# State space stage: another order of ScalarE's first steps, two scan inputs moved to VectorE, softplus and silu intermediates in PSUM

### What is the reference?

```python
h = h + _L1_attn_ref(_layernorm(h, axis=-1), ...)   # then a ternary MLP

def _L1_attn_ref(x_in, W_in, W_x, W_dt, b_dt, A_log, D_param, W_out, ln_g, ln_b):
    xz = x_in @ W_in
    x, z = (xz[..., :D], xz[..., D:])
    proj = x @ W_x
    delta_raw = proj[..., :D]
    B_ssm = proj[..., D:D + N]
    C_ssm = proj[..., D + N:]
    delta = jax.nn.softplus(delta_raw @ W_dt + b_dt)
    A = -jnp.exp(A_log)
    dA = jnp.exp(jnp.einsum('bld,dn->bldn', delta, A))
    dBx = jnp.einsum('bld,bln->bldn', delta * x, B_ssm)
    def step(h, inp):
        dA_t, dBx_t, C_t = inp
        h = dA_t * h + dBx_t
        y_t = jnp.einsum('bdn,bn->bd', h, C_t)
        return (h, y_t)
    _, ys = jax.lax.scan(step, h0, xs)
    y = jnp.moveaxis(ys, 0, 1) + x * D_param
    y = y * jax.nn.silu(z) @ W_out
    res = y + x_in
    ...                                              # layer norm with ln_g, ln_b
```

### What was edited?

ScalarE takes the first two squares before it copies the B and C rows, and VectorE takes the rest of that copy after two steps of the series. On the odd cores u1 is projected after the first spread rows of B instead of before them. Units 0, 1 and 8 of each half (odd cores) get their scan input from VectorE, which reads B in PSUM; before it was units 7 and 15. The exp(-|u|) and the running product of the second half's softplus, and the silu intermediates of both halves, move from SBUF to PSUM. The steps of the second softplus (from unit 4 to 6), of its x product (6 to 8), of z and of silu stand at other units.

```diff
--- before.py
+++ after.py
@@ -1343,8 +1343,7 @@
     ln_b, sq_at = area(at, [E])
     n_sq = len(LOG1P)
     squares, at = area(sq_at, [KC, n_sq, L])
-    z_e, z_at = area(sq_at, [KC, L])
-    z_one, _ = area(z_at, [KC, L])
+    z_e, _ = area(sq_at, [KC, L])
     bc_rest, at = area(at, [L], parts=BC_ROWS)
     bc_parts, at = area(at, [L], BF16, parts=BC_ROWS)
     bc_mid, at = area(at, [L], BF16, parts=BC_ROWS)
@@ -1387,7 +1386,7 @@
 
     def pooled(u):
         carried, _, i = units[u]
-        return i % 8 != 7 if carried else i % 2 == (0 if first_out else 1)
+        return i not in (0, 1, 8) if carried else i % 2 == (0 if first_out else 1)
 
     by_pool = [u for u in range(len(units)) if pooled(u)]
     by_dve = [u for u in range(len(units)) if not pooled(u)]
@@ -1444,8 +1443,17 @@
 
     HOME = dict(u0=0, bc=1024, x0=2048 if first_out else 512, u1=3072, x1=2048 if first_out else 3584,
                 z0=3584, z1=3072 if first_out else 3584)
-    leading = ["u0", "bc", "x0", "x1", "u1"] if first_out else ["u0", "bc", "x0", "u1"]
-    during = {8: "z0", 10: "z1"} if first_out else {1: "x1", 8: "z0", 10: "z1"}
+    leading, following = (["u0", "bc", "x0", "x1"], ["u1"]) if first_out else (["u0", "bc", "x0", "u1"], [])
+    during = {8: "z0", 10: "z1"} if first_out else {1: "x1", 9: "z0", 14: "z1"}
+    X1_AT, Z_AT = 1, (12, 13) if first_out else (12, 17)
+    EXP_AT, SOFTPLUS_AT, DX_AT = (1, 6, 8) if first_out else (2, 7, 9)
+    ONE_AT, INVERT_AT, SILU_AT = ((12, 13), (16, 17), (18, 19)) if first_out else ((11, 16), (14, 19), (13, 18))
+    tail_at = 3072 if first_out else 3584
+    series = psum[:, tail_at:tail_at + tokens]
+    z_one = [psum[:, at:at + n_out] for at in ((3584, 3072) if first_out else (3584, 3584))]
     pick = w["picks"]
 
     with stage(signal, "mamba", "in_full", "u_taken", "x_taken", "z_taken", "abs_done", "neg_exp", "squared", "z_exp",
@@ -1456,7 +1464,7 @@
              z_one_done, z_ln, z_inv, z_done, d_full, bc_high, bc_rested, bc_mid_done, bc_low_in,
              bc_ready, b_full, b_kept, b_used, c_full, c_kept, decayed, pool_input, scan_done,
              hc_done, hc_last, y_done, y_kept, ln_in, chain):
-        kinds = [*leading, *during.values()]
+        kinds = [*leading, *following, *during.values()]
 
         def first_col(kind):
             return first_out if kind[0] == "z" else 0
@@ -1474,12 +1482,10 @@
                 c = int(kind[1]) if kind != "bc" else 0
                 if kind == "x1" and first_out:
                     pe.wait_ge(x_taken, 1)
-                elif kind == "z0" and not first_out:
-                    pe.wait_ge(x_taken, 2)
-                elif kind[0] == "z" and first_out:
-                    pe.wait_ge(u_taken, 2)
+                elif kind == "z0" or kind == "z1" and first_out:
+                    pe.wait_ge(d_full, 3)
                 elif kind == "z1":
-                    pe.wait_ge(z_taken, 1)
+                    pe.wait_ge(z_done, 1)
                 weights, a = {"z": (w["win"], E + c * P), "x": (w["win"], c * P), "b": (w["wub"], 0),
                               "u": (w["wu"], c * P)}[kind[0]]
                 rows = BC_ROWS if kind == "bc" else P
@@ -1526,8 +1532,8 @@
                     pe.wait_ge(hc_last, 1)
                 if u == n_carried:
                     pe.wait_ge(u_taken, 2)
-                if c == 1 and i == 0:
-                    pe.wait_ge(z_taken, 2)
+                if i == 0 and (c == 1 or first_out):
+                    pe.wait_ge(z_done, KC)
                 for n, at in pieces(u):
                     last = pe.matmul(sum_banks[c][:, 0:n_out], w["ident"][:, :], states_of(u)[:, at],
                                      start=n == 0, stop=n == NS - 1)
@@ -1538,6 +1544,9 @@
             AHEAD, BEHIND = 2, 3
             n_rep = 0
             for u in range(-AHEAD, len(units)):
+                if u == 0:
+                    for kind in following:
+                        project(kind)
                 if u >= 0 and u in during:
                     project(during[u])
                 if u + AHEAD < len(units) and u + AHEAD in rep_units:
@@ -1559,7 +1568,11 @@
             def take_exp(c):
 
                 act.wait_ge(abs_done, c + 1)
-                act.activation(e_in[:, c, cols], e_in[:, c, cols], ACT.Exp, scale=-1.0).then_inc(neg_exp, 1)
+                if c:
+                    act.wait_ge(x_taken, 2)
+                    act.wait_ge(u_taken, 2)
+                act.activation(series if c else e_in[:, c, cols], e_in[:, c, cols], ACT.Exp, scale=-1.0)\
+                   .then_inc(neg_exp, 1)
 
             def take_u(c):
                 act.activation(dx[:, c, cols], product(act, f"u{c}"), ACT.Identity, bias=w["bdt"][:, c:c + 1])\
@@ -1572,8 +1585,8 @@
             def take_squares(c, which):
                 act.wait_ge(neg_exp, c + 1)
                 for i in which:
-                    act.activation(squares[:, c, i, cols], e_in[:, c, cols], ACT.Square, scale=LOG1P_SCALE,
-                                   bias=w["shifts"][:, i:i + 1]).then_inc(squared, 1)
+                    act.activation(squares[:, c, i, cols], series if c else e_in[:, c, cols], ACT.Square,
+                                   scale=LOG1P_SCALE, bias=w["shifts"][:, i:i + 1]).then_inc(squared, 1)
 
             def take_z(c):
                 src = product(act, f"z{c}")
@@ -1584,7 +1597,7 @@
             def invert(c):
 
                 act.wait_ge(z_one_done, c + 1)
-                act.activation(z_e[:, c, out_cols], z_one[:, c, out_cols], ACT.Ln).then_inc(z_ln, 1)
+                act.activation(z_e[:, c, out_cols], z_one[c], ACT.Ln).then_inc(z_ln, 1)
                 act.wait_ge(z_ln, c + 1)
                 act.activation(z_e[:, c, out_cols], z_e[:, c, out_cols], ACT.Exp, scale=-1.0).then_inc(z_inv, 1)
 
@@ -1614,48 +1627,61 @@
 
             take_abs(0)
             take_exp(0)
+            take_squares(0, range(2))
             act.activation(bc_parts[:, cols], product(act, "bc", BC_ROWS), ACT.Copy).then_inc(bc_high, 1)
-            take_squares(0, range(n_sq))
+            take_squares(0, range(2, n_sq))
             take_u(0)
             act.wait_ge(bc_rested, 1)
             act.activation(bc_parts[middle, cols], bc_rest[middle, cols], ACT.Copy).then_inc(bc_ready, 1)
-            if "x1" in leading:
-                take_x1()
-            take_abs(1)
+            if not first_out:
+                take_abs(1)
             keep_b(0)
             for u in range(len(units)):
                 decays(u)
                 if u == 0:
-                    take_exp(1)
+                    if "x1" in leading:
+                        take_x1()
+                    if first_out:
+                        take_abs(1)
                     take_u(1)
                 keep_b(u + 1)
                 keep_c(u)
-                if u < n_sq:
-                    take_squares(1, [u])
-                if u in during and during[u] == "x1":
+                if u == EXP_AT:
+                    take_exp(1)
+                if EXP_AT <= u < EXP_AT + n_sq:
+                    take_squares(1, [u - EXP_AT])
+                if u == X1_AT and "x1" not in leading:
                     take_x1()
-                elif u in during:
-                    take_z(int(during[u][1]))
-                if u in (14, 15):
-                    invert(u - 14)
+                if u in Z_AT:
+                    take_z(Z_AT.index(u))
+                if u in INVERT_AT:
+                    invert(INVERT_AT.index(u))
 
         @block.vector
         def _(dve):
             step = Chain(dve, chain)
 
+            def rest_of_bc():
+                dve.wait_ge(bc_high, 1)
+                dve.tensor_tensor(bc_rest[:, cols], product(dve, "bc", BC_ROWS), bc_parts[:, cols], ALU.subtract)\
+                   .then_inc(bc_rested, 1)
             def softplus(c):
 
                 for i, (_, extra) in enumerate(LOG1P):
-                    dve.wait_ge(squared, n_sq * c + i + 1)
-                    step(dve.scalar_tensor_tensor(out=delta[:, c, cols], in0=squares[:, c, i, cols],
-                                                  scalar=LOG1P_SCALE ** 2 * extra,
-                                                  in1=delta[:, c, cols] if i else e_in[:, c, cols],
+                    dve.wait_ge(squared, n_sq * (c + 1) if c else i + 1)
+                    sum_in = series if c else delta[:, 0, cols] if i else e_in[:, 0, cols]
+                    step(dve.scalar_tensor_tensor(out=series if c else delta[:, 0, cols], in0=squares[:, c, i, cols],
+                                                  scalar=LOG1P_SCALE ** 2 * extra, in1=sum_in,
                                                   op0=ALU.add, op1=ALU.mult))
                     if not c and i == 1:
+                        rest_of_bc()
+                    elif not c and i == 2:
                         dve.tensor_copy(xs[:, 0, cols], product(dve, "x0")).then_inc(x_taken, 1)
                 dve.wait_ge(u_taken, c + 1)
```

(25 more changed lines are left out.)

### What did one profiled run look like?

One profiled execution on the slowest core, in us unless ns is written; L12 is line 12 of the kernel. 1 busy time (PEld: TensorE's weight loads), 2 busy tenths in 40 slices (PEclk: granted clock), 3 DMA queues, 4 the chain that ended last, 5 costly groups with the idle time before them and its releaser, 6 DMA issues. The chain is left out here.

```text
span 420.1 us, 4418 instructions; the slowest of 8 cores (408.7 to 420.1 us)
## 1 busy us (share of the span) xinstructions
PE 266.8 (64%) x1434; PEld 147.1 (35%) x1434; DVE 260.3 (62%) x569; ACT 173.9 (41%) x340; POOL 188.0 (45%) x135
## 2 busy tenths in 40 slices
PE   0882073099677687688899689994386332018637
PEld 0571031053132332243334356883143020017526
DVE  0739014067979778768845270299724799999740
ACT  1085015044143363274597433222245848369011
POOL 0802050119999999991000215140012739668302
PEclk9997568588589699799999999999578555555868
DMA  6997833876730007603000000000000000000000
GB/s 139 324 241 88 225 79 118 208 158 145 167 70 0 0 19 134 206 33 117 1 2 2 2 1 0 2 1 0 0 25 2 0 0 1 0 0 1 2 1 12
DMA packets 17204, 26.49 MB, mean 63 GB/s; under 512 B 6316, under 2 KB 13020, under 8 KB 16660
## 3 DMA queue, kind: packets, MB, share of 16 engines
q1 hardware_dynamic: 16084, 22.79, 23.0%
q10 hardware_dynamic: 1088, 3.33, 2.6%
HBM read 21.61 MB, written 4.56 MB: 62 GB/s over the span
## 5 line engine op out<-in xcount | busy, mean ns | idle before, releaser
L1225 DVE CUSTOM_DVE_ANT_0 psum<-psum,bias_q 128x640 f32<-128x640 f32 x80 | 65.4, 837 | 35.8 <-PE psum L231 35.4
L1322 ACT ACTIVATE arena<-psum 128x640 f32<-128x640 f32 x60 | 40.9, 703 | 40.6 <-DVE psum L1243 37.0
L231 PE MATMUL psum<-arena 114*128 114x512 bf16 (+1 forms) x160 | 39.2, 341 | 21.3 <-DMA arena<-qk_dram 16.8
L1436 POOL TENSOR_TENSOR bias_k<-bias_q,arena 128x512 f32<-128x512 f32 x28 | 35.9, 1301 | 21.9 <-ACT bias_q L1608 17.0
L1169 PE MATMUL psum<-arena 114*128 114x128 bf16 (+3 forms) x152 | 35.4, 303 | 14.9 <-ACT arena L1322 10.8
L1495 PE MATMUL psum<-arena,picks 96*128 96x128 bf16 (+1 forms) x58 | 15.3, 388 | 44.8 <-DVE bias_k L1436 31.8
L1717 DVE TENSOR_TENSOR_SCAN late<-psum,bias_k 128x512 f32<-128x512 f32 x32 | 37.2, 1206 | 7.8 <-POOL bias_k L1436 7.7
L1243 DVE TENSOR_TENSOR psum<-psum,bias_k 128x384 f32<-128x384 f32 (+1 forms) x60 | 31.3, 527 | 15.3 <-PE psum L1169 15.3
L1602 ACT ACTIVATE psum<-arena,a_rep 128x512 f32<-128x512 f32 (+1 forms) x64 | 32.3, 531 | 17.9 <-DVE late L1717 17.0
L1191 PE MATMUL psum<-arena 128*32 128x512 f32 (+1 forms) x240 | 30.7, 467 | 0.9 <-ACT y_ft L1322 0.9
L213 POOL TENSOR_TENSOR arena<-arena 128x384 f32<-128x384 f32 (+2 forms) x24 | 15.9, 664 | 34.1 <-ACT arena L206 33.8
(11 more groups left out here) (163 smaller groups left out, 605.8 us busy)
## 6 DMA issues: line engine op xcount, KB each, us to landing
bias_q<-skew_q SPq DMA_DIRECT2D x16, 192.0 KB, 4.9
bias_k<-skew_k SPq DMA_DIRECT2D x16, 144.0 KB, 5.7
arena<-in_x SPq DMA_DIRECT2D x4, 512.0 KB, 14.6
qk_dram<-arena SPq DMA_DIRECT2D x4, 480.0 KB, 7.7
arena<-qk_dram SPq DMA_DIRECT2D x8, 240.0 KB
arena<-qk_dram SPq DMA_DIRECT2D x8, 160.0 KB
wfc<-in_wfc ACTq DMA_DIRECT2D x1, 1024.0 KB, 14.9
wpj<-in_wpj ACTq DMA_DIRECT2D x1, 1024.0 KB, 17.9
```

The source lines that it names most:

```text
L231: last = pe.matmul(out[:, a:min(a + 512, n)], lhsT, rhs[:, a:min(a + 512, n)], start=start, stop=stop)
L1225: dve.tensor_tensor_reduce(out=slot(e)[:, 0:L], in0=slot(e)[:, 0:L], in1=bias_q[:, w0:w0 + L], scale=1.0, scalar=LOWEST, op0=ALU.add, op1= ...
L1322: act.activation(probs[n % NP][:, 0:tokens], slot(e)[:, 0:tokens], ACT.Exp).then_inc(exp_done, 1)
L1436: return eng.tensor_tensor(scan_input(u), b, x, ALU.mult)
```

### What were the times without the change?

| | us |
|---|---|
| median of 3 runs (lowest to highest) | 421.91 (420.48 to 423.03) |
| the profiled execution | 421.94 |
| its span on the slowest core | 420.1 |
| spans of the odd cores | 417.3 to 420.1 |
| spans of the even cores | 408.7 to 412.6 |
| VectorE busy in the span | 260.3 (62%) |
| ScalarE busy | 173.9 (41%) |
| GpSimd busy | 188.0 (45%) |

### What did the forecast say?

The prediction took VectorE to bound the state space on the slowest cores. Opening, softplus and silu summed to 0.7 - 2.2 - 3.2 = -4.7 us, giving 417.4 us, within 414.8 to 420.4.

### Did it help?

Run time went down by 1.4%.

| | before | after |
|---|---|---|
| median, us (all runs of the first comparison) | 422.22 | 417.03 |
| ratio of the undisturbed runs (95% interval) | | 0.9858 (0.9817 to 0.9900) |
| span of the profiled execution, slowest core | 420.1 | 414.0 |
| spans of the odd cores | 417.3 to 420.1 | 410.9 to 414.0 |
| spans of the even cores | 408.7 to 412.6 | 401.2 to 406.8 |

The ratio stands for some 6 us (1.42% of 422.22). One run of the changed kernel, at 428.27 us, was disturbed on one die; the ratio leaves it out, the median does not.

What follows compares the result with a forecast made beforehand.

Steps and rivals of the forecast that it cites:

- Softplus: Second half's softplus: four steps fall from 5.78 us to 0.9 us each, 3.6 in all, 2.2 us gained.
- Silu: Silu steps in the state space: three hits from meeting GpSimd (1.39 and 1.24 against 0.27 us) fall away, 3.2 us gained.
- All of it: The 3.2 us silu gain counts fully, as VectorE is busy 39.56 of 39.70 us from 338.8 to 378.5 us.
- The opening: Before the series: six scans and two inputs done by 335.2 us, against 334.5 for six scans before, 0.7 us lost.
- The course: Early scans: first near 322 us instead of 324.93, second near 325.7, the next at ScalarE's pace of 1.8 us.
- The two terms of the placement: Second half's softplus and silu in the state space: gains of 2.2 us and 3.2 us.
- the even cores end well below: Cores other than the slowest: they end some 9 us earlier and set nothing.

### Why was the prediction right, and where a step missed?

The main cause of the gain is the placement: it took some 5.5 us out of VectorE's work in the state space, 2.4 in softplus and 3.1 in silu. With the second softplus and silu in PSUM and the order of steps on the odd cores (the ones that set the time) as before, the kernel took 415.98 us, 0.9874 of the kernel before (0.9828 to 0.9920); the full change gave 0.9858 (0.9817 to 0.9900). With both intermediates returned to SBUF and the new order kept, it took 420.62 us, 0.9956 of before.

The mechanism is contention between VectorE and GpSimd in SBUF. In the kernel before, four softplus steps with all operands in SBUF took 5.78 us while GpSimd multiplied, and 3.40 us once the running product lay in PSUM. When VectorE took over all scan inputs of the image tokens, so that GpSimd had nothing to do there, the same steps with all operands in SBUF took 3.37 us. GpSimd pays as well: in the kernel with both intermediates back in SBUF, three of its products beside these steps took 4.87 us, against 1.26 us for one alone. One input moved to PSUM is enough. The squares, the other input of each softplus step, stayed in SBUF. Where the result goes made no difference: on an even core the last silu step of a half, 512 columns wide, took 1.63 us beside GpSimd with all operands in SBUF, and 0.69 us beside GpSimd in the changed kernel, where one input lies in PSUM and the result still goes to SBUF. The Trainium skill, SBUF — State Buffer, section "Who interferes with whom", says that a VectorE instruction with two SBUF inputs contends with a GpSimd instruction that reads SBUF, and that one with at most one SBUF input, outside what the page calls the "2-port perf modes", does not. These durations agree with that rule.

Point by point:

- **Softplus was predicted to gain 2.2 us.** It gained 2.4: the estimate of 0.9 us a step, scaled from a 0.68 us step of 512 columns with one operand in PSUM, was 0.85 measured.
- **Silu was predicted to gain 3.2 us**, as three of its six steps met GpSimd. The six fell from 4.84 to 1.73 us, a gain of 3.1.
- **All of it was said to lie on the path**, as VectorE was busy 39.56 of 39.70 us from the end of the second half's softplus to the first text scan. It did: this middle of the state space stage shrank from 40.4 to 34.9 us, which is 3.1 us of silu, 2.25 us of two scans that now run earlier, and 0.1 us more.
- **The opening (from the start of the stage to the second half's softplus) was predicted to lose 0.7 us. This step missed.** Its four scans took 28.4 us before, and six in the old pace would have needed 28.4 + 2.25 = 30.6 us; the new opening took 29.6 to 30.4 us, a gain of 0.2 to 1.0 us. The course was as forecast: an early first scan, a second one that waits for its decay, a third 2.5 us after it, then one scan each 1.8 us. The sum was not. With its own second scan at 325.7 us, four steps of 1.8 us and 1.2 us for the last scan, six scans end at 334.1 us, not at the 335.2 that the prediction named, and 334.1 is 0.4 us earlier than the 334.5 of before; counted from the start of the stage it is 30.3 us, where 29.6 to 30.4 were measured. Of the 1.1 us between them the prediction says nothing; the two scan inputs that VectorE took over (0.69 us each) do not fill them, since the trace has both ahead of the first scan, where VectorE had idled 5.4 us before. Of the four odd cores, the two with the shorter opening granted TensorE 0.79 of its full clock in it, the other two 0.72, and the projection of x1 took 2.43 us on the former against 4.12.
- **The end of the stage was not in the sum.** VectorE's last wait for TensorE's sum over the states was 2.55 to 2.75 us on all four odd cores before. After, it was 1.26 us on two and 2.6 to 2.8 on the other two. On the first two the last 16 matmuls took 2.05 us at a granted clock of 1.00 (2.4 GHz); on the others, and before, 3.35 to 3.6 us at a mean of 0.53 to 0.58, so for the most part at the lower level (1.2 GHz). It is worth 1.3 to 1.5 us where it falls. What brings the clock up there stays open.

The forecast was 4.7 us, 417.4 us in time; some 6 us were measured. That the median of 417.03 us comes so close to the forecast is partly luck: the ratio of 0.9858 stands for 416.2 us. The state space stage itself, from its input to VectorE's last step, shrank from 95.2 to between 87.9 and 88.7 us on the odd cores. In the profiled execution of the changed kernel it began 0.5 us later than before, and the work behind it took the same 21 us. The two terms of the placement, 5.4 us, were sized within 0.2 us each; what was too low was the opening (by 0.9 to 1.7 us) and the missing end (0 to 1.4 us on the odd cores). That the even cores end well below was right as well: 401.2 to 406.8 us. It held because the placement relieved them too. With both intermediates in SBUF under the new order they ended at 414.2 to 419.4 us, and one of them was the slowest core there and in one of nine further runs of that kernel.

In the time of the whole kernel nothing measurable is left of the new order beside the placement: the kernel with the old order on its odd cores and the new placement has a stage of 87.4 to 88.4 us, the full change one of 87.9 to 88.7, against 95.2 before. In the former the opening is the old one (28.2 to 28.6 us for four scans), softplus gives 2.4 us, the middle 3.0 us, and the end 1.4 us and more on all four cores. Up to the end of the middle the full change is 0.3 to 1.4 us ahead of it (68.7 to 69.5 us against 69.8 to 70.1), and the end takes that back, where the clock rose on all four cores of the one and on two of the other. By itself, without PSUM, the order did gain 3.0 us of stage (95.2 to 92.2): 1.4 us at the end, where the clock rose on all four cores, 0.9 in the opening and 0.7 in the middle. The six silu steps gave 1.0 us (3.83 against 4.84), as one of them slid to a moment at which GpSimd idles. That part is the same cost avoided in a second way, and cannot be had twice.

One such meeting is left. The product of the first half's result with silu, 128 columns with both inputs in SBUF, stands after the first text scans and takes 1.25 to 1.46 us on all four odd cores, before as after. With the placement alone it fell between two operations of GpSimd on one core and took 0.29 us; that core's end of the stage took 17.25 us, the others' 18.4. The same placement would be worth about 1.2 us there; this is an estimate from these two durations, and no run tried it.

These rows carry this. First VectorE and GpSimd in the changed kernel, on its slowest core:

```profile
357.80 0.29 DVE L1701 SCALAR_TENSOR_TENSOR arena<-psum,arena 128x128 f32<-128x128 f32 x1
...
385.13 1.46 DVE L1711 TENSOR_TENSOR arena<-arena 128x128 f32<-128x128 f32 x1
```

```profile
357.42 1.26 POOL L1435 TENSOR_TENSOR bias_k<-bias_q,arena 128x512 f32<-128x512 f32 x1 [1.45 <-DVE late L1742]
...
383.95 2.48 POOL L1440 TENSOR_TENSOR bias_q<-bias_q,late 128x512 f32<-128x512 f32 x2
```

Then the last silu step of a half on an even core (core 0), in the kernel before and, below it, in the changed one. The second row of each pair is what GpSimd did beside it:

```profile
327.94 1.63 DVE L1676 SCALAR_TENSOR_TENSOR arena<-arena 128x512 f32<-128x512 f32 x1
325.65 3.38 POOL L1441 TENSOR_TENSOR bias_q<-bias_q 128x512 f32<-128x512 f32 x2
```

```profile
313.32 0.69 DVE L1701 SCALAR_TENSOR_TENSOR arena<-psum,arena 128x512 f32<-128x512 f32 x1
312.75 1.26 POOL L1440 TENSOR_TENSOR bias_q<-bias_q 128x512 f32<-128x512 f32 x1
```

Last the same step of an odd core, with all operands in SBUF and GpSimd idle:

```profile
361.03 0.29 DVE L1702 SCALAR_TENSOR_TENSOR arena<-arena 128x128 f32<-128x128 f32 x1
```

With one input in PSUM the step takes 0.29 us inside a product of GpSimd (357.42 to 358.68 us), as it does in SBUF with GpSimd idle. The product at 385.13 us, with both inputs in SBUF, takes 1.46 us and ends only when GpSimd's second operation has ended.

### What carries over to other kernels?

Where VectorE is the limit and GpSimd works beside it, look for VectorE steps whose mean exceeds that of the same shape elsewhere in the trace (here 1.4 us against 0.85, and 1.39 against 0.27), and move one of their two SBUF inputs to free PSUM. Price a reordering after that, not before: part of what it seems to give can be the same contention avoided. Give equal care to the cores that do not set the time: with both intermediates in SBUF under the new order they ended 3 to 11 us later than in the kernel before, and in two of ten runs one of them was the slowest.

### What did the runs show of the hardware?

A small step can pay for a whole one of the other engine: VectorE's product of 128 columns with both inputs in SBUF took 0.27 us alone and 1.39 beside GpSimd, whose operation of 512 columns takes 1.26 us. And starting the first scan 3.4 to 4.5 us earlier bought at most 1 us, since the second one waited for its decay and ScalarE's 1.8 us per unit set the pace until the second softplus.
